# Attention 1 of a fused transformer kernel: half of its heads scored straight from fp32 pairs, the other half stacked through DRAM behind them

### What does this kernel compute?

```python
x = layer_norm(hidden_states, ln1_w, ln1_b)
q = (x @ q_w + q_b).reshape(B, LQ, H, HD).transpose(0, 2, 1, 3)
k = (encoder_hidden_states @ k_w + k_b).reshape(B, LK, H, HD).transpose(0, 2, 1, 3)
v = (encoder_hidden_states @ v_w + v_b).reshape(B, LK, H, HD).transpose(0, 2, 1, 3)
scores = jnp.einsum('bhqd,bhkd->bhqk', q, k) * scale
scores = jnp.where(mask, scores, mask_value)
attn = jax.nn.softmax(scores, axis=-1)
out = jnp.einsum('bhqk,bhkd->bhqd', attn, v)
```

### What does the change do?

The first eight units of attention 1 are now pairs of heads of tile 0 for one row tile each, scored in two bursts of four by `score_pair` from fp32 `QF` and `KBY[0]`; VectorE adds the mask and takes the minimum in one operation for each half, and writes the scores to `TS`, from where ScalarE takes the exp. The last eight units are heads of tile 1 as before, stacked for keys and queries through DRAM. The key and query projections of tile 1, their split (now all on GpSimd) and the values stand inside the attention's stages. The selection matmuls and their copies are gone, the key mask is loaded behind the first three chunks of weights, the means' variances stand ahead of the keys, and `KBY`, `RSP` and `WS` have buffers of their own.

```diff
-HEAD_ORDER = [t * HPT + e + 2 * i for t in range(DT) for e in range(2) for i in range(HPT // 2)]
+PAIRED = 8
...
+def stacked(k, u):
+    return k == 0 and u >= PAIRED
+
+def place(k, u):
+    t, rest = divmod(u, PAIRED if k == 0 else BURST)
+    return (t, *divmod(rest, BURST))
+
 def items(k, u):
-    return [(HEAD_ORDER[u], i) for i in range(2)] if k == 0 else [(2 * u + i, 0) for i in range(2)]
+    if stacked(k, u):
+        e, i = divmod(u - PAIRED, BURST)
+        return [(HPT + 2 * i + e, rt) for rt in range(2)]
+    t, rt, g = place(k, u)
+    return [(t * HPT + 2 * g + i, rt) for i in range(2)]
...
-    out = [("table", LOG_EXP), ("warm", 7)] + each(("center", 0)) + [("k", 0, 0), ("k_split", 0, 0), ("key_mask",)] + each(("rstd", 0))
-    out += [("k", 0, 1), ("k_split", 0, 1), ("fold_bias", 0), ("bias_put", 0)] + split("q", 0) + [("v", 0), ("masks",), ("q_stack", 0, 0), ("v_put", 0)]
-    out += attend(0, between={0: [("q_stack", 0, 1)], 1: [("q_stack", 0, 2)], 3: [("q_stack", 0, 3)]})
+    out = [("table", LOG_EXP), ("warm", 7)] + each(("center", 0)) + [("warm", 2)] + each(("rstd", 0)) + [("k", 0, 0)]
+    out += [("fold_bias", 0), ("bias_put", 0), ("q", 0, 0), ("masks",), ("burst", 0, 0, 4)]
+    out += attend(0, between={0: [("k", 0, 1), ("split", KEYS), ("q", 0, 1), ("split", QUERIES)], 1: [("v", 0)], 3: [("v_put", 0)], 4: [("burst", 0, 4, 4)]})
...
 def turned_by_scalar(k, u):
-    return u < 5 if k else u % 4 == 1
+    return u < units(k) - 3 if k else u % 4 == 1 if stacked(k, u) else u % 2 == 1
...
+                if kind == "split":
+                    which, row = a[0], 0
+                    sp.wait_ge(parts_ready[which], 1)
+                    sp.dma_start(split_dram[which].rearrange("c p n -> p c n"), (KP, QP)[which][:, :, :]).then_inc(saved[which], 16)
+                    sp.wait_ge(saved[which], 16)
+                    for run in RUNS:
+                        first = PARTS - run if which == KEYS else 0
+                        src = split_dram[which, first:first + run].rearrange("c (r h) n -> (c r) h n", h=HPT)
+                        sp.dma_start((KST, QST)[which][row:row + run * HD, :, :], src).then_inc(stack_loaded[which], 16)
+                        row += run * HD
...
+            def stacked_scores(u):
+                if u == PAIRED:
+                    pe.wait_ge(key_mask_stored, 16)
+                    pe.wait_ge(ones_ready, 1)
+                    for which in (KEYS, QUERIES):
+                        pe.wait_ge(stack_loaded[which], STACK_DMAS)
+                ps = open_bank(("scores", 0, u))
+                for h, rt in items(0, u):
+                    last = pe.matmul(ps[:, halves[rt]], QST[0:SROWS + 1, h - HPT, rt * R:(rt + 1) * R], KST[0:SROWS + 1, h - HPT, :], start=True, stop=True)
+                close_bank(("scores", 0, u), last)
...
-                products = [(w, HEAD_ORDER[w], slice(0, S)) for w in both] if k == 0 else [(w, 2 * w + i, slice(i * R, (i + 1) * R)) for i in range(2) for w in both]
+                products = [(i, w) for i in range(2) for w in both] if not stacked(k, v) else [(0, w) for w in both]
...
-                    if k == 0:
-                        dve.tensor_reduce(NM[:, 0, u, :], two(ps), AX.X, ALU.min).then_inc(scores_min, 1)
+                    if stacked(k, u):
+                        dve.tensor_reduce(NM[:, k, u, :], two(ps), AX.X, ALU.min).then_inc(scores_min, 1)
...
+                    if not stacked(k, u):
                         for i in range(2):
-                            last = dve.tensor_tensor_reduce(TS[:, n % HEADS, i, :], TS[:, n % HEADS, i, :], (C1, C2)[k - 1][:, :], 1.0, BIG, ALU.add, ALU.min, NM[:, k, u, i:i + 1])
-                        last.then_inc(scores_min, 1)
+                            src = TS[:, n % HEADS, i, :] if k else ps[:, halves[i]]
+                            last = dve.tensor_tensor_reduce(TS[:, n % HEADS, i, :], src, (C0, C1, C2)[k][:, :], 1.0, BIG, ALU.add, ALU.min, NM[:, k, u, i:i + 1])
+                        last.then_inc(scores_min if k else drain_sem(key), 1)
```

More of the change, by code:

```diff
@@ L50 @@
 ATTS = 3
-HEAD_ORDER = [t * HPT + e + 2 * i for t in range(DT) for e in range(2) for i in range(HPT // 2)]
 HEADS = 4
 TURN_LAG = [3, 2, 2]
+BURST = 4
 PARTS = 3
 KEYS, QUERIES = 0, 1
-BURST = 4
 RUNS = [3, 2, 1]
 SROWS = sum(RUNS) * HD
-STACK = [[PARTS - run + i for run in RUNS for i in range(run)], [i for run in RUNS for i in range(run)]]
+PAIRED = 8
+RUNS = [3, 2, 1]
 WEIGHTS = [
@@ L202, in norm @@
         return out + [("table", table)] * bool(table) + each(("normed", n), of=of) * (n not in FOLDED)
-    def split(which, k):
-        return [(name, k, tile) for tile in range(DT) for name in (which, which + "_split")]
     def attend(k, of=both, between={}):
@@ L248, in banks_of @@
         k, u = a
-        return [("scores", k, u)] * (k == 0 and u < units(k)) + [("probsT", k, u - TURN_LAG[k])] * (0 <= u - TURN_LAG[k] < units(k))
+        return [("scores", k, u)] * (u < units(k) and stacked(k, u)) + [("probsT", k, u - TURN_LAG[k])] * (0 <= u - TURN_LAG[k] < units(k))
     if kind == "busy":
@@ L288, in bank_plan @@
     return slots
-def split_by_pool(which, k, tile):
-    return tile == 1
 def together(i):
@@ L344, in program @@
         M0U = sb("M0U", S, dt=U8)
+        C0 = sb("C0", S)
         CM = sb("CM", S, dt=BF16)
@@ L358, in program @@
         VP = [sb(f"VP{i}", ST, NH // 2, 2, 2, HD) for i in range(2)]
-        KF = sb("KF", DT, S)
-        KP = sb("KP", DT, PARTS, S, dt=BF16)
         QF = sb("QF", DT, S)
[L364 to L369, removed]
+        KBY = [sb(f"KBY{k}", DT, 2, S) for k in range(ATTS)]
+        KB = sb("KB", ATTS, 2)
+        KF = sb("KF", S)
+        KP, QP = sb("KP", PARTS, S, dt=BF16), sb("QP", PARTS, S, dt=BF16)
+        KST, QST = sb("KST", HPT, S, dt=BF16), sb("QST", HPT, S, dt=BF16)
         K3 = V3 = sb("K3", DT, S)
@@ L402, in program @@
         PT3 = whole(1, 1)[:, 0:ST * R].rearrange("p (t n) -> p t n", t=ST)
[L405 to L409, removed]
+        RSP = sb("RSP", SCANS, STEP, S)
+        WS = sb("WS", DT, STEP, S)
         SP_ = sb("SP", SCANS, STEP, S)
@@ L464, in program @@
         norm_done = per_stream("norm_done")
[L466 to L472, removed]
+        kinds = ("keys", "queries")
+        remainder, second_part = [sem(f"{kind}_remainder") for kind in kinds], [sem(f"{kind}_second_part") for kind in kinds]
+        parts_ready, saved, stack_loaded = ([sem(f"{kind}_{name}") for kind in kinds] for name in ("parts_ready", "saved", "stack_loaded"))
         STACK_DMAS = 16 * len(RUNS)
+        key_mask_loaded = sem("key_mask_loaded")
+        key_mask_ready = sem("key_mask_ready")
+        key_mask_stored = sem("key_mask_stored")
+        ones_ready = sem("ones_ready")
         scores_min = sem("scores_min")
@@ L500, in program, with unstacked_before, probs_done, unit_of @@
         BEFORE = [sum(units(i) for i in range(k)) for k in range(ATTS + 1)]
-        def probs_done(n):
-            return emptied(("scores", 0, n)) if n < BEFORE[1] else (probs_ready, n - BEFORE[1] + 1)
+        def unstacked_before(k, u):
+            return u if k == 0 else BEFORE[k] + u - (units(0) - PAIRED)
+        def probs_done(k, u):
+            return emptied(("scores", k, u)) if stacked(k, u) else (probs_ready, unstacked_before(k, u) + 1)
+        def unit_of(n):
+            k = sum(n >= BEFORE[i + 1] for i in range(ATTS))
+            return k, n - BEFORE[k]
         def wt(name, kt, m0, m1):
@@ L547, in rows_of @@
             return ps[:, 0:DT * R].rearrange("p (t n) -> p t n", t=DT)
[L549 to L581, removed]
         def chunk_move(c):
@@ L639, in _ @@
                 sp.dma_start(buf, src).then_inc(masks_loaded, 16)
[L641 to L656, removed]
@@ L658, in _ @@
             for stage in order:
                 kind, *a = stage
[L660 to L667, removed]
@@ L669, in _ @@
+                if stage == ("split", QUERIES):
                     for c in range(FIRST_CHUNKS, len(CHUNK)):
@@ L809, in fold_bias @@
                 close_bank(("bias", n), last)
-            def stack(which, k, j):
-                name = "kq"[which]
-                key, n = (name + "_stack", k, j), columns_of(name, k)
-                pe.wait_ge(select_ready, 1)
-                pe.wait_ge(parts_ready[which][0], turn_of(which, k) + 1)
-                ps = open_bank(key)
-                for i, h in enumerate(group(name, k, j)):
-                    for c in range(PARTS):
-                        last = pe.matmul(ps[:, i * n:(i + 1) * n], SELECT[:, c, h % HPT], (KP, QP)[which][:, 0, c, 0:n],
-                                         start=(c == 0), stop=(c == PARTS - 1))
-                close_bank(key, last)
[L824 to L828, removed]
-            def head_stacked(which, k, h):
-                if by_tensor(which, k, h // HPT):
-                    return emptied((which + "_stack", k, HEAD_ORDER.index(h) // heads_per_bank(which, k)))
```

(150 more changed lines are left out.)

51 lines of the change are left out of this document (20 added, 31 removed).

### What does the profiler show before the change?

How to read it: one execution, slowest core, us unless ns; L and a number is a source line. 1 busy time by engine, 2 the same in 40 slices (tenths; PEclk the granted TensorE clock), 3 DMA queues, 4 the chain that set the end, 5 groups by cost and what they waited for, 6 DMA issues and landing times.

```text
span 204.4 us, 3558 instructions; the slowest of 8 cores (201.6 to 204.4 us)
## 1 busy us (share of the span) xinstructions
PE 177.2 (87%) x1260; PEld 140.7 (69%) x1260; DVE 117.6 (58%) x300; ACT 99.8 (49%) x288; POOL 31.3 (15%) x44
## 2 busy tenths in 40 slices
PE   8387878988599999999977999889988899899883
PEld 3285655656499979998965879768547545677852
DVE  6253876765600157938995557669875279842031
ACT  1254686851667065372161562537871249706610
POOL 7215000008000000346573000000000200000000
PEclk9889999999999999999999999999799999999998
DMA  4945549999980067000000000000000000000000
GB/s 85 231 152 115 120 100 253 302 303 332 355 302 13 0 180 234 0 3 2 0 0 0 5 0 0 0 3 0 0 3 0 0 5 0 2 3 0 0 0 26
DMA packets 5520, 15.98 MB, mean 78 GB/s; under 512 B 976, under 2 KB 3296, under 8 KB 4736
## 3 DMA queue, kind: packets, MB, share of 16 engines
q1 hardware_dynamic: 5504, 15.77, 26.3%
HBM read 15.04 MB, written 0.72 MB: 77 GB/s over the span
## 4 chain that ended last, share of the span: by engine, by line
PE 58%; DVE 20%; issue 6%; DMA 6%; ACT 5%; SPq 2%; POOL 1%; DVEq 0%; POOLq 0%; ACTq 0%
PE bank L723 25%; PE bank L890 7%; PE bank L870 3%; PE bank L844 3%; PE bank L730 3%; DVE AREA L1406 3%; DMA W<-wts 3%; DVE AREA L1418 3%; PE bank L691 2%; PE bank L942 2%; PE bank L988 2%; DVE AREA L1409 2%; DMA KST<-split_dram 2%; DVE SP L1508 2%; ACT AREA L1155 2%
## 5 line engine op out<-in xcount | busy, mean ns | idle before, releaser
L723 PE MATMUL bank<-AREA,W 128*128 128x128 f32 x288 | 35.0, 278 | 1.2 <-ACT AREA L1166 0.7
L723 PEld LDWEIGHTS bank<-AREA,W 128*128 128x128 f32 x288 | 33.2, 192 | 2.7 <-DVE AREA L1433 1.0
L870 PE MATMUL bank<-CON,AREA 128*128 128x128 f32 x128 | 20.5, 284 | 2.2 <-ACT AREA L1155 2.0
L890 PE MATMUL bank<-AREA,VP 128*32 128x128 f32 (+1 forms) x192 | 17.9, 322 | 3.8 <-DVE AREA L1418 2.5
L870 PEld LDWEIGHTS bank<-CON,AREA 128*128 128x128 f32 x128 | 14.3, 143 | 9.2 <-issue 8.8
L723 PE MATMUL bank<-Y,W 128*128 128x128 f32 (+1 forms) x120 | 17.0, 294 | 2.9 <-DVE Y L1373 2.0
L1155 ACT ACTIVATE AREA<-AREA,NM 128x256 f32<-128x256 f32 x32 | 15.9, 501 | 7.1 <-DVE NM L1409 7.0
L723 PEld LDWEIGHTS bank<-Y,W 128*128 128x128 f32 x120 | 14.9, 191 | 6.2 <-DVE Y L1373 2.8
L1155 ACT ACTIVATE AREA<-bank,NM 128x256 f32<-128x256 f32 x32 | 14.8, 475 | 4.5 <-DVE NM L1397 4.5
L1120 ACT ACTIVATE Y<-AREA 128x256 f32<-128x256 f32 x12 | 5.0, 416 | 24.5 <-DVE AREA L1355 24.5
L890 PEld LDWEIGHTS bank<-AREA,VP 128*32 128x32 f32 x192 | 10.6, 113 | 8.3 <-issue 5.1
(11 more groups left out here) (181 smaller groups left out, 311.1 us busy)
## 6 DMA issues: line engine op xcount, KB each, us to landing
W<-wts SPq DMA_DIRECT2D x2, 2048.0 KB, 11.4
W<-wts SPq DMA_DIRECT2D x2, 768.0 KB, 15.6
W<-wts SPq DMA_DIRECT2D x1, 1536.0 KB, 28.3
W<-wts SPq DMA_DIRECT2D x1, 1280.0 KB, 21.4
W<-wts SPq DMA_DIRECT2D x1, 1152.0 KB, 18.1
W<-wts SPq DMA_DIRECT2D x1, 1024.0 KB, 25.2
W<-wts SPq DMA_DIRECT2D x3, 256.0 KB, 6.0
SP<-con SPq DMA_DIRECT2D x1, 512.0 KB, 16.5
```

The costliest lines, as they stand in the source:

```text
L723: last = pe.matmul(ps[:, mt * n:(mt + 1) * n], wt(name, kt, m0 + mt * P, m0 + (mt + 1) * P), rhs(kt), start=(kt == 0), stop=(kt == kts - 1))
L870: last = pe.transpose(ps[:, kt * S + i * R:kt * S + (i + 1) * R], PR[:, (BEFORE[k] + v) % HEADS, i, kt * P:(kt + 1) * P], ident)
L890: last = pe.matmul(long_bank[p0:p0 + 2 * HD, t * S:t * S + columns(k)], value_buffer[k][:, kt, h // 2, h % 2].rearrange("p a d -> p (a d)" ...
```

### How fast was the old version?

| | before |
|---|---|
| median of 3 runs | 206.72 us (206.67 to 207.33) |
| profiled execution | 206.5 us |
| its span (slowest core; cores 201.6 to 204.4) | 204.4 us |
| PE busy / DVE / ACT / POOL | 87% / 58% / 49% / 15% |
| granted clock of TensorE, by core | 0.981 to 1.0 |
| weights W loaded, first three chunks | 256 KB each, 6.0 us to landing |

### What happened to the run time?

Slower: a run takes 1.5% more time than it did.

| | before | after |
|---|---|---|
| median of 4 runs each | 206.69 us | 209.73 us |
| ratio, 95% interval | | 1.0149 (1.0094 to 1.0205) |
| profiled execution | 206.5 us | 209.04 us |
| its span, slowest core | 204.4 us | 207.2 us |
| spans of the eight cores | 201.6 to 204.4 us | 202.9 to 207.2 us |

One execution of the changed kernel (226.97 us, with four cores at a granted clock of 0.82 to 0.83) was in a slower state; the ratios here and in the experiments leave such executions out, while the medians are over all (without it the median after is 209.04 us).

The account below looks back on a forecast made before the run. The prediction took the kernel as bound by when the first scores can run, then by attention's pace. Sum: 206.7 - 1.7 (unit 8 earlier) + 0.7 (slow clock) = 205.7 us, range 203.3 to 208.5.

Parts of the forecast that it names:

- the early start of the first eight units: Start of attention 1: first burst at about 13.4 from fp32 keys and queries, 7.4 us earlier, mostly lost before unit 8.
- TensorE's arrival at unit 8: Attention 1, ahead of the last eight units: TensorE has done the work before unit 8 by about 25.5.
- the idle stretch: TensorE ahead of unit 8, waiting for the stack: idle for 4 to 5 us.
- the step by which unit 8 starts at about 30: First of the last eight units: starts at 29 to 31, about 30, against 31.69, a gain of 1.7 us.
- The key parts: Tile 1's split keys, ready at 18.3: burst end 14.5, projection and drain 1.9, GpSimd's split 2.0.
- the first burst: First scores of attention 1: a burst of four takes 1.1 us, from about 13.4 to 14.5.
- From the queries' store to unit 8: Trip through DRAM: query save near 22, unit 8 about 30; earlier trips took 9.25 us (queries) and 7.2 (first keys).
- The 31.69 us of before: Start of that tile's first scores in the kernel before, against which unit 8's about 30 was held.
- 0.7 us for the slow clock behind the stall: Behind TensorE's idle stretch: work at 1.2 instead of 2.4 GHz, charged 0.7 us.
- The prediction's strongest way to the other side: Query transfers meet returning keys, take 11 us; unit 8 at 33, slow clock adds 1 us: 209.0 us; slower had 0.25.
- -1.7 and +0.7: The sum's two terms: unit 8 starting 1.7 us earlier, and 0.7 us charged for the slow clock behind the stall.

### Why was the prediction wrong?

The main cause: the last eight units of attention 1 take their scores from a stack of split keys and queries that goes out to DRAM and comes back too late. TensorE is idle for 5.4 to 6.8 us ahead of the first of them (unit 8) on every core, until the queries' loads land, and then works at half the clock for some 4 us. When nobody waited for the stack, the kernel took 200.76 us instead of 209.73.

- Right: the early start of the first eight units, scored in pairs from fp32, isn't the gain. They started 6.6 us earlier on the slowest core and 6.8 us by the medians, and that time was spent in the wait. The prediction put TensorE's arrival at unit 8 at about 25.5; without the wait the median core got there at 25.52. It put the idle stretch at 4 to 5 us, which was too short.
- Right: the paired form is no cost of its own. In the kernel where nobody waited, attention 1 ended at 41.24 us on the median core, against 46.48 before.
- Wrong, and this turned the sign: the step by which unit 8 starts at about 30, against 31.69 before, for a gain of 1.7 us. It started at 31.49 on the median core and at 34.50 on the slowest. Three terms of that sum were off:
  - The key parts were to be ready for their store at 18.3 (the terms given for it, 14.5, 1.9 and 2.0, make 18.4). The median core issued the store at 19.0. Most of that is the first burst: it was put at 1.1 us, from a row of the chain of waits with five of a burst's matmuls; a burst has eight and took 1.49 us on seven cores. The slowest core issued the store at 21.35, as its burst (2.44 us) and most of the projection behind it ran at half clock.
  - From the queries' store to unit 8 the prediction took 8 us. Its two sources were 7.2 us of the keys before and 9.25 us of the queries before; the second is no latency on most cores, where unit 8 of the kernel before came after other work of TensorE and did not wait. The changed kernel measured 8.9 us on the median core and 9.7 on the slowest. The excess over 7.2 lies in the store on the median core: issued right behind the three loads of the keys, the queries' store took 3.8 to 4.6 us, where the keys' store, with the queue empty, took 2.1 to 2.4. With both stores issued ahead of the loads, unit 8 came 2.1 us earlier and the kernel was level with the one before (206.08 us). On the slowest core the queries' loads took 4.4 to 4.6 us as well, where those on the other cores took 2.7 to 3.9, but for one of 4.3. The loads of the next weights are issued right behind them, and other cores load theirs at that time; no run separates what these cost.
  - The 31.69 us of before came from its slowest core, which waited for its stack by a little (0.64 us of idle; the last of its queries' loads landed at about 31.6); the median core was at 30.52. An estimate made for an ordinary core was held against the slowest one, which is a gift of 1.2 us.
- Wrong in size: 0.7 us for the slow clock behind the stall. The stage from unit 8 to the end of attention 1 grew from 15.96 to 17.88 us on the median core. With 24 matmuls that compute nothing used put into the stall it took 15.72 on all cores, and the kernel gained 2.1 us. The price was read from four matmuls at the start of the kernel (2.04 against 1.03 us); the slow clock lasts for some 4 us of full work in a stage whose engine is busy nine tenths of the time, so it is paid almost in full.

A whole burst of this kind in the timeline of the kernel before, eight matmuls in 1.47 us:

```profile
136.77 1.47 PE L844 MATMUL bank<-KST,QF 32*128 32x512 f32 x8 [0.59 <-DVE KST L1311]
```

The prediction's strongest way to the other side came to 209.0 us, near the 209.73 measured, and it did name the meeting of the queries' store with the returning keys. That the sum comes so near is in part luck: it had unit 8 at 33 and 1 us for the clock, where the median core had 31.49 and about 2 us.

In sum the prediction had -1.7 and +0.7. On the median core it was +1.0 for unit 8 and +1.9 for the stage behind it, by difference of medians; attention 1 ended 2.3 us later there, and 4.2 us later on the slowest core. The median span rose by 2.1 us and the time by 3.0. The 0.9 us between them is probably the spread of the cores, as a chain of transfers that nothing hides passes on each core's own delay, and the slowest core had a half clock in its first burst besides; no run isolates it.

What stands open: why one core's clock is at half behind 12 us in one execution and another's in the next, and what both rearrangements together (tile 1 first, and both stores ahead of the loads) would give, which was not run. A low clock at the start was seen in the kernel before too (0.69 from 9 to 14 us on core 1), and no run here isolates it.

### What carries over to other kernels?

When work moves behind something so that it "overlaps", follow the longest latency chain that starts in it (here projection, split, store, loads) to the instruction that waits for it, and start that chain first. Putting it ahead of the first burst delayed that burst by 1.1 us and made the kernel 6 us faster. In an in-order queue, issue all stores before the first wait for one of them; here that brought the first unit that needs the stack forward by 2.1 us. A stall of TensorE costs its length, and where the clock falls, as with the stalls of 2.1 us and more here, also the slow work behind it, 1.2 to 2.6 us in these kernels; price both from the stage that follows. Read a row's count before you take its time for a whole operation, and hold an estimate for an ordinary core against an ordinary core.

### What did the runs show of the hardware?

- In the changed kernel and the four made from it, an idle stretch of TensorE of 0 to 1.7 us ahead of the first unit that needs the stack left the stage behind it at 15.7 us; stretches of 2.1 to 6.8 us made it 16.9 to 18.3 us. Among the long stretches the cost does not follow the length: in the changed kernel the stage took 17.1 us behind 6.08 us of idle on one core, 18.15 behind 5.37 on another.
- The same store of 192 KB took 2.1 to 2.4 us on an empty queue and 3.8 to 4.6 us right behind the keys' three loads (384 KB together), both in the changed kernel; issued 0.9 us later behind these loads, with tile 1 ahead of the first burst, it took 2.1 to 3.0 us. By the Trainium skill, "DMA: Bandwidth & Descriptors", Anatomy of one DMA, one transfer issued by GpSimd has a fixed part of about 2.0 us and its bytes come on top at 436 GB/s. By that an estimate for 192 KB is 2.5 us; these stores were issued by the sync queue, and on the empty queue they come near it with 2.1 to 2.4 us, but right behind the loads they do not.
- A round trip through DRAM of this size, from the issue of the store to the first matmul that uses what the loads bring, took 6.6 to 9.8 us in these kernels, for 192 KB out and 384 KB back.
